# The second attention as one stream of 64 heads, its stacks of q and k built through DRAM with 96 rows

### What is the reference?

```python
x = L0_attn_Z_in                                  # (4, 256, 256)
x = x + 0.5 * _L0_ffn_ref(_layernorm(x), ...)
x = x + _L0_attn_ref(_layernorm(x), ...)
x = x + 0.5 * _L0_ffn_ref(_layernorm(x), ...)
x = x + 0.5 * _L1_ffn_ref(_layernorm(x), ...)
x = x + _L1_attn_ref(_layernorm(x), ...)          # the stage that the change touches
x = x + 0.5 * _L1_ffn_ref(_layernorm(x), ...)

def _L1_attn_ref(hidden_states, w_dkv, w_q, w_uk, w_uv, w_o):
    HIDDEN = 256
    HEADS = 16
    HEAD_DIM = HIDDEN // HEADS
    KV_DIM = 128
    SLOPE = 0.0625
    def alibi_bias(seq_len):
        i = jnp.arange(seq_len)[:, None]
        j = jnp.arange(seq_len)[None, :]
        return jnp.where(j <= i, -SLOPE * (i - j).astype(jnp.float32), -jnp.inf)
    B, S, _ = hidden_states.shape
    scale = HEAD_DIM ** (-0.5)
    c_kv = hidden_states @ w_dkv.T
    q = (hidden_states @ w_q.T).reshape(B, S, HEADS, HEAD_DIM)
    k = (c_kv @ w_uk.T).reshape(B, S, HEADS, HEAD_DIM)
    v = (c_kv @ w_uv.T).reshape(B, S, HEADS, HEAD_DIM)
    scores = jnp.einsum('bqhd,bkhd->bhqk', q, k) * scale
    scores = scores + alibi_bias(S)[None, None]
    attn = jax.nn.softmax(scores, axis=-1)
    out = jnp.einsum('bhqk,bkhd->bqhd', attn, v).reshape(B, S, HIDDEN)
    return out @ w_o.T
```

### What was edited?

The high and low parts of q and k are written to DRAM (`split_out`) and read back in the order of the stacks: both heads of a pair together, 32 rows for each part, 96 rows in all. The q stack is shared by the two heads; the k stack of each head has zeros in the rows of the other. ScalarE rounds q to fp32r (`round_q`), POOL rounds k (`round_pair`). The shift, its low part and the ALiBi rows become rows 96 to 127 of q and k, so that the transposed scores are one contraction over 128 rows and the matmul L797 is gone; the shift is turned by four transposes, not three. The evictions of v move from VectorE to ScalarE. The two loops become one loop of 64 heads, with the layer norm, transposes and projections of block 1 placed at fixed steps of it. The selection matrix and its load are gone.

```diff
+PAIRS = HEADS // 2
+PAIR = 2 * HD
+K_ROWS = 3 * PAIR
+ONE_COL = K_ROWS + 4
 GROUP = 4
-ONE_ROW, LATE_ROW = 2 * GROUP, 32
 TURN = 6
 SUM = 12
 OUT_STEPS = (27, 29, 32, 34, 36, 38)
-Z_STEP = 33
-Q_STEPS = (36, 38, 40)
+Z_HALVES = (5, 7)
+C_STEP = 9
+Q_STEPS = (11, 15)
+K_STEPS = (13, 17)
+V_STEPS = (27, 44)
+LN_STEPS = (57, 61)
+Z_STEP = 66
+HALF = PAIRS // 2
+SLOTS = 8
+AHEAD = 6
+STACKED = 16 * 9
+
 
 
...
+        qs = sb("qs", [P, SLOTS, SEQ], F32R)
+        ks = sb("ks", [P, SLOTS, 2, SEQ], F32R)
+        q_raw = sb("q_raw", [P, 2, HALF, SEQ])
+        k_raw = sb("k_raw", [P, 2, HALF, 2, SEQ])
         va = sb("va", [P, BT, HEADS, SLOT])
...
+            def write(b, m, kind):
+                hi, lo, hi_s, lo_s = ((qh, ql, qh_s, ql_s), (kh, kl, kh_s, kl_s))[kind]
+                sp.wait_ge(hi_s, 2 * b + m + 1)
+                sp.wait_ge(lo_s, 2 * b + m + 1)
+                for i, src in enumerate((hi, lo)):
+                    sp.dma_start(split_out[kind, i, b, P * m:P * (m + 1), :], src[:, m, :].bitcast(F32))\
+                      .then_inc(written_s[kind][m], 16)
+
+            def read(h):
+                n, m, i = h // 2, h % 2, h % 2
+                b, cols, rows = n // 2, slice(n % 2 * SEQ, (n % 2 + 1) * SEQ), slice(P * m, P * (m + 1))
+                if h >= 2:
+                    sp.wait_ge(pair_s, HALF * (h - 1))
+                    sp.wait_ge(q_pair_s, HALF * (h - 1))
+                sp.wait_ge(written_s[0][m], 32 * (b + 1))
+                for part, hl in enumerate((0, 1, 0)):
+                    sp.dma_start(q_raw[PAIR * part:PAIR * (part + 1), i, :, :],
+                                 split_out[0, hl, b, rows, cols].rearrange("(a r) q -> r a q", r=PAIR))\
+                      .then_inc(stack_s[i], 16)
+                sp.wait_ge(written_s[1][m], 32 * (b + 1))
+                for part, hl in enumerate((0, 0, 1)):
+                    src = split_out[1, hl, b, rows, cols].rearrange("(a e r) q -> e r a q", e=2, r=HD)
+                    for e in range(2):
+                        r = PAIR * part + HD * e
+                        sp.dma_start(k_raw[r:r + HD, i, :, e, :], src[e]).then_inc(stack_s[i], 16)
 
             load_x(0)
...
                 sp.dma_start(bias[:, :], bias_in).then_inc(sel_in_s, 16)
+                sp.dma_start(rows_raw, rows_in).then_inc(sel_in_s, 16)
+                sp.dma_start(k_raw[0:K_ROWS, :, :, :, :].rearrange("p i a e q -> p (i a e q)"),
+                             zeros_in.partition_broadcast(K_ROWS)).then_inc(zero_s, 16)
+                sp.wait_ge(zero_s, 16)
+                for m, kind in ((0, 0), (0, 1), (1, 1), (1, 0)):
+                    write(0, m, kind)
+                for h in range(4):
+                    read(h)
+                for m, kind in ((0, 0), (0, 1), (1, 0), (1, 1)):
+                    write(1, m, kind)
+                for h in range(4, 8):
+                    read(h)
...
+            def round_pair(gp):
+                h, slot = gp // HALF, gp % SLOTS
+                if gp % HALF == 0:
+                    pool.wait_ge(stack_s[h % 2], STACKED * (h // 2 + 1))
+                if gp >= SLOTS:
+                    pool.wait_ge(t_ps, 2 * (gp - SLOTS) + 2)
+                nc.gpsimd.tensor_copy(ks[0:K_ROWS, slot, :, :], k_raw[0:K_ROWS, h % 2, gp % HALF, :, :]).then_inc(pair_s, 1)
+
...
-                    else:
+                    elif st.kind != "attn1":
                         ln_scale(st.p + b + 1)
-                    if st.kind == "attn1":
-                        for hd in range(2 * HEADS * b, 2 * HEADS * (b + 1)):
+                    elif b == 0:
+                        for gp in range(HALF):
+                            round_pair(gp)
+                        ln_scale(st.p + 1)
+                        for gp in range(HALF, AHEAD):
+                            round_pair(gp)
+                        for hd in range(4 * HEADS):
+                            if hd % 2 == 0 and hd // 2 + AHEAD < 4 * PAIRS:
+                                round_pair(hd // 2 + AHEAD)
+                            if hd == LN_STEPS[0] - TURN + 1:
+                                ln_scale(st.p + 2)
                             mask(hd)
...
-                pe.wait_ge(sel_s, 1)
                 split_ready(p)
+                project_c(0)
                 project_q(0, 0)
+                project_k(0, 0)
+                pe.wait_ge(acc_s, E * f0 + U1 * st.d1 - 1)
+                project_k(0, 1)
                 project_q(0, 1)
-                project_c(0)
-                for b in range(2):
-                    stack_q(b, 0)
-                    stack_q(b, 1)
-                    if b:
-                        out_back(1, 0)
-                        out_back(1, 1)
-                    project_k(b, 0)
-                    project_k(b, 1)
-                    if b:
-                        out_turn(1, 0)
-                        out_turn(1, 1)
-                    project_v(b)
-                    if b:
-                        out_project(1, 0)
-                        out_project(1, 1)
-                    stack_k(b, 0)
-                    pe.wait_ge(v_s, b + 1)
-                    for hb in range(2 * HEADS + SUM):
-                        hd = 2 * HEADS * b + hb
-                        if hb < HEADS and hb % 2 == 0:
-                            pe.wait_ge(*q_stacks_done(b, hb // 2))
-                            pe.wait_ge(*k_stacks_done(b, hb // 2))
-                        if hb < 2 * HEADS:
-                            scores(hd)
-                        if hb < LATE:
-                            pair, kind = late_stack(hb)
-                            (stack_q if kind == "q" else stack_k)(b, pair)
-                        if hb % GROUP == 1 and GROUP < hb < 2 * HEADS + GROUP:
-                            shift_turn(hd // GROUP - 1)
-                        if TURN <= hb < 2 * HEADS + TURN:
-                            scores_t(hd - TURN)
-                        if hb % GROUP == 0 and hb >= SUM:
-                            for c in range(2):
-                                pv((hd - SUM) // GROUP, c)
-                        if hb in OUT_STEPS:
-                            i = OUT_STEPS.index(hb)
-                            (out_back, out_turn, out_project)[i % 3](2 * b, i // 3)
-                        if hb == Z_STEP and (b == 0 or st.after):
-                            pe.wait_ge(sm_s, 2 * HEADS * (b + 1))
-                            transposes(p + b + 1)
-                        if hb == Q_STEPS[0] and b == 0:
-                            split_ready(p + 1)
-                            project_q(1, 0)
-                        if hb == Q_STEPS[1] and b == 0:
-                            project_q(1, 1)
-                        if hb == Q_STEPS[2] and b == 0:
-                            project_c(1)
+                project_v(0)
+                project_v(1)
+                for s in range(4 * HEADS + SUM):
+                    if s < 4 * HEADS:
+                        scores(s)
+                    if s % GROUP == 1 and GROUP < s < 4 * HEADS + GROUP:
+                        shift_turn(s // GROUP - 1)
+                    if TURN <= s < 4 * HEADS + TURN:
+                        scores_t(s - TURN)
+                    if s % GROUP == 0 and s >= SUM:
+                        for c in range(2):
+                            pv((s - SUM) // GROUP, c)
+                    for n in range(3):
+                        if s - HEADS * n in OUT_STEPS:
+                            i = OUT_STEPS.index(s - HEADS * n)
+                            (out_back, out_turn, out_project)[i % 3](n, i // 3)
+                    if s in Z_HALVES:
+                        half_transposes(p + 1, Z_HALVES.index(s))
+                    if s == C_STEP:
+                        split_ready(p + 1)
+                        project_c(1)
+                    if s in Q_STEPS:
+                        project_q(1, Q_STEPS.index(s))
+                    if s in K_STEPS:
+                        project_k(1, K_STEPS.index(s))
+                    if s in V_STEPS:
+                        project_v(2 + V_STEPS.index(s))
+                    if s == Z_STEP and st.after:
+                        pe.wait_ge(sm_s, 4 * HEADS)
+                        transposes(p + 2)
                 if st.after != "ffn1":
                     for step in (out_back, out_turn, out_project):
                         step(3, 0)
                         step(3, 1)
...
-            def stack(bank, table, m, pair, hi, lo):
-                pe.matmul(ps[:, bank, :], sel[:, table, pair % 4, :], hi[:, m, :], start=True, stop=False)
-                pe.matmul(ps[:, bank, :], sel[:, table + 1, pair % 4, :], lo[:, m, :], start=False, stop=True)\
-                  .then_inc(st_ps, 1)
-
...
             def scores(hd):
 
-                t0, h = (hd // HEADS % 2) * SEQ, hd % HEADS
-                r0, r1 = STEP * (h % 2), STEP * (h % 2) + ROWS
+                slot, e = head(hd)
```

(233 more changed lines are left out.)

172 lines of the change are left out of this document (28 added, 144 removed).

### What does the profiler show before the change?

One profiled execution on the slowest core, in us unless ns is written; L12 is line 12 of the kernel. 1 busy time (PEld: TensorE's weight loads), 2 busy tenths in 40 slices (PEclk: granted clock), 3 DMA queues, 4 the chain that ended last, 5 costly groups with the idle time before them and its releaser, 6 DMA issues.

```text
span 631.0 us, 9323 instructions
## 1 busy us (share of the span) xinstructions
PE 580.0 (92%) x3218; PEld 470.9 (75%) x3218; DVE 422.4 (67%) x1249; ACT 250.6 (40%) x525; POOL 110.1 (17%) x163
## 2 busy tenths in 40 slices
PE   1999999999789999999996798899998999989995
PEld 1888888888568888888885687656666666658885
DVE  3677985877863557748777999764542794315986
ACT  3557434642223433335336244323433363333341
POOL 1001000110110000001006428111211032213442
PEclk9999999999789999999999798955558995558999
DMA  5322202000000000000000300000000000000001
GB/s 174 105 96 76 84 28 57 18 2 0 1 1 1 1 1 2 1 0 2 2 0 2 134 21 1 1 1 0 2 2 1 0 2 1 2 0 2 1 34 34
DMA packets 7102, 14.01 MB, mean 22 GB/s; under 512 B 1296, under 2 KB 3600, under 8 KB 6928
## 3 DMA queue, kind: packets, MB, share of 16 engines
q1 hardware_dynamic: 6000, 12.91, 6.3%
q10 hardware_dynamic: 1056, 0.51, 0.3%
HBM read 12.37 MB, written 1.05 MB: 21 GB/s over the span
## 4 chain that ended last, share of the span: by engine, by line
PE 80%; DVE 11%; issue 4%; ACT 2%; POOL 1%; DMA 1%; ACTq 1%; DVEq 0%; POOLq 0%
PE ps L498 19%; PE ps L500 18%; PE ps L499 18%; PE ps L797 4%; PE ps L814 3%; DVE gel L1293 3%; PE ps L774 3%; PE ps L802 2%; PE ps L744 2%; PE ps L786 2%; PE ps L508 2%; PE ps L772 2%; PE ps L745 1%; DVE z L1215 1%; DVE gel L1291 1%
## 5 line engine op out<-in xcount | busy, mean ns | idle before, releaser
L498 PE MATMUL ps<-zh,w0u_h 128*128 128x512 f32 x256 | 102.4, 400 | 2.5 <-issue 2.5
L500 PE MATMUL ps<-zl,w0u_h 128*128 128x512 f32 x256 | 101.8, 397 | 0.0
L499 PE MATMUL ps<-zh,w0u_l 128*128 128x512 f32 x256 | 101.5, 396 | 0.0
L945 ACT ACTIVATE gel<-ps 128x512 f32<-128x512 f32 x64 | 38.2, 597 | 104.1 <-PE ps L500 103.9
L1311 DVE TENSOR_TENSOR act<-gel,ps 128x512 f32<-128x512 f32 x64 | 43.8, 684 | 52.7 <-ACT gel L945 52.7
L498 PE MATMUL ps<-w0d_h,ah 128*128 128x256 f32 x256 | 73.3, 286 | 1.3 <-DVE al L1318 1.0
L1571 DVE CUSTOM_DVE_ANT_0 ps<-ps,bias 128x128 f32<-128x128 f32 (+1 forms) x128 | 43.1, 381 | 44.2 <-PE ps L774 43.9
L499 PE MATMUL ps<-w0d_h,al 128*128 128x256 f32 x256 | 72.4, 283 | 0.0
L500 PE MATMUL ps<-w0d_l,ah 128*128 128x256 f32 x256 | 72.4, 283 | 0.0
L1318 DVE TENSOR_TENSOR al<-act,ah 128x512 fp32r<-128x512 f32 x64 | 43.9, 686 | 23.5 <-ACT ah L951 23.2
L498 PEld LDWEIGHTS ps<-zh,w0u_h 128*128 128x128 f32 x256 | 48.7, 190 | 12.0 <-issue 2.9
(11 more groups left out here) (189 smaller groups left out, 1243.0 us busy)
## 6 DMA issues: line engine op xcount, KB each, us to landing
stage<-in_w_dram SPq DMA_DIRECT2D x16, 384.0 KB, 3.0
stage<-in_w_dram SPq DMA_DIRECT2D x8, 256.0 KB, 2.6
pbt<-in_sel_dram SPq DMA_DIRECT2D x1, 1280.0 KB, 7.3
x<-in_x_dram SPq DMA_DIRECT2D x2, 512.0 KB, 5.3
out_dram<-x SPq DMA_DIRECT2D x2, 512.0 KB, 2.9
va<-in_wa_dram SPq DMA_DIRECT2D x1, 896.0 KB, 5.0
post_b<-in_posts_dram ACTq DMA_DIRECT2D x1, 388.0 KB, 6.1
bias<-in_bias_dram SPq DMA_DIRECT2D x1, 192.0 KB, 7.8
```

What stands on the lines that cost most here:

```text
L498: pe.matmul(o, lh, rh, start=start, stop=False, **kw)
L499: pe.matmul(o, ll, rh, start=False, stop=False, **kw)
L500: return pe.matmul(o, lh, rl, start=False, stop=stop, **kw)
L945: nc.scalar.activation(gel[:, n % 2, :], ps[:, 2 * (n % 2), :], ACT.Gelu_apprx_tanh).then_inc(gelu_s, 1)
```

### How long did it take before?

| | |
|---|---|
| time, 3 runs | 636.63 us (632.98 to 636.9) |
| profiled execution | 632.82 us, its span 631.0 us |
| TensorE busy | 580.0 us (92%) |
| VectorE / ScalarE / POOL busy | 422.4 / 250.6 / 110.1 us |
| DMA | 14.01 MB, 22 GB/s over the span |
| the second attention | about 405 to 574 us of the span |
| its first loop / second loop begins | 409.80 us / 499.89 us |
| bias and maximum, VectorE L1571 | 298 ns (128 columns), 465 ns (256 columns), and 141 ns for each of two read-outs |
| exp, ScalarE L1101 | 493 ns a head |
| mask, POOL L463 | 408 ns a head |
| scores (L772, L774) and one stack (L744, L745) with the clock at 1.00, chain of waits from 503.20 us | 0.25 and 0.17, 0.43 and 0.23 us |
| a load of 384 KB / a store of 512 KB, issue to landing | 3.0 us / 2.9 us |

### What was predicted before the run?

TensorE's queue bounds the second attention: loop start 420, cold heads and projections to 461, 49 heads to 525, output and drain to 543 instead of 574 us, 31 us less. Predicted 606 us, range 583 to 657 us.

### Did it help?

Faster: a run takes 8.0% less time than it did.

The changed kernel takes 584.79 us (median of 4 runs, 581.63 to 585.49); the kernel before, beside it, 634.81 us. The ratio is 0.9202, with a 95% interval of 0.915 to 0.9255: faster by 50.0 us. The forecast was 606 us, with 583 to 657 as its range; the result lies 1.8 us above the lower end.

What follows compares the result with a forecast made beforehand.

Steps and rivals of the forecast that it cites:

- TensorE's queue sets the end, and the clock decides between 606 and 653 us: Second attention: TensorE busy without a gap; 606 us if the clock rises, about 653 us if it stays at 0.50.
- The trip through DRAM leaves TensorE idle about 10 us, the heads start at 420 us: Before the loop of heads: the stacks' round trip through DRAM idles TensorE about 10 us; loop start 420 us.
- A cold start of some 15 heads, then the dense projections of block 1 raise the clock, to 461 us: Loop start: 15 heads at 2.1 us and 10 us of cold projections, from 420 to 461 us.
- Once it is up, the taller stacks hold the clock: Rest of the head loop: stacks of 96 and 128 rows keep the raised clock, heads at 1.3 us.
- 49 heads at 1.3 us, and output work of 12 us beside them: After the cold start: 49 heads at 1.3 us to 525 us, then output work 12 and drain 6 to 543.
- Without overlap a head costs 2.08 us at the low clock: Heads on 96 and 128 rows: scores 1.44, product with v 1.44/4, transposes about 0.28 us, against 1.61 before.
- The forecast of 653 us: Strongest opposing case: clock stays at 0.50, 15 to 20 us slower; slower by over 1% given chance 0.3.
- 64 heads at 0.47 us: Second attention, opposing case at clock 0.50: heads cost 30 us more in all.
- VectorE is near the limit at the high clock: Heads at full clock: TensorE about 1.2 us, VectorE 1.05 us plus shifts, say 1.3 us with POOL's rounding beside it.

### Why was the prediction right, and where it was mis-sized?

**Main cause.** The larger part of the gain of 50 us is TensorE's clock in the second attention, and there the clock follows the height of the matmuls, the number of rows that they contract. With the changed kernel left as it is, but its score products contracted over 64 rows in place of 96 and 128 (same columns, order and transfers; exp scaled by 0, so that its values stay finite), the clock stayed at 0.50 up to 528 us, through most of the loop, and the kernel took 634.58 us: 49.8 us more than the 584.79 us of the change, and what the kernel before takes (634.81 us) within the spread of the runs. The scale of exp isn't what did it: with the products cut to 32 and 64 rows and exp left alone the clock was as low (0.855 over the span, against 0.859). With 80 rows the kernel took 598.82 us.

The other part is removed work. The time at the low clock follows from span and mean clock (twice the share missing from 1.00, times the span): 141 us in the kernel before, 55 in the changed one, 91 with 80 rows, 178 with 64 rows, and 106 in the kernel before with its contractions filled up to 64 rows. From 80 rows to the changed kernel 36 us less at the low clock shorten the span by 13.3 us, and the filling-up has 35 us less and 13.5 us. At that rate the 86 us that the change has less are worth about 33 of the 47 us between the spans, and some 14 us are left for the rest (no stacks, no shift matmul, one loop, less the 9.7 us by which the heads start later). This is an estimate from single traces. It also says why the run with 64 rows is as slow as the kernel before: it spends 37 us more at the low clock. Heads at the same clock cost nearly the same in both designs: four of them took 6.44 us in the kernel before and 6.49 us with 64 rows at 0.50, and 4.26 us in the kernel before and 4.06 us in the changed one at 1.00.

That it is height and not the new schedule or other data is shown by the kernel before: with its contractions of 48 and 33 rows filled up to 64 by rows that add zero it took 617.0 us, 17 us less (ratio 0.9732, 0.9651 to 0.9813). Its first loop ran at 0.50 and needed 6.44 us for four heads; its second ran at 1.00 and needed 4.27 us, where the unfilled one fell to 0.50 after 21 us.

The Trainium skill, "TensorE: Matmul & The Clock Gate", section "What's actually happening", has the clock set by how busy TensorE has been recently. By the busy column alone that isn't what decides here: TensorE was busy 38.52 of 39.00 us at 0.50 in the kernel before, and 5.83 of 10.00 us at 0.99 in the changed one. The measurement decides: with the height alone changed, the clock changed.

Point by point:

- *TensorE's queue sets the end, and the clock decides between 606 and 653 us.* Right in kind. Both ends were seen, each about 20 us below the forecast: 584.79 us with the clock mostly at 1.00, and 634.58 us with it mostly at 0.50, when the score products were cut to 64 rows.
- *The trip through DRAM leaves TensorE idle about 10 us, the heads start at 420 us.* Right: TensorE stood still for 9.64 us, up to 419.5 us, and the heads start 9.7 us later than before. From 410 to 416 us the DMA engines moved 227 to 380 GB/s, and the clock fell to 0.50.
- *A cold start of some 15 heads, then the dense projections of block 1 raise the clock, to 461 us.* The end came out right by luck: at 459.6 us the product with v of the fourth group of four heads began. The way there was wrong, and so was the trigger. The clock was back at about 429.5 us, ahead of the first projection at 434.5 us; what ran there were the tall score products and transposes. The stretch was long nevertheless because TensorE was idle for about 10 of the 40 us from 420 to 460, waiting for other engines, where the forecast had it busy at the low clock.
- *Once it is up, the taller stacks hold the clock.* Right: from 444 to 530 us it read 1.00. With 80 rows it fell again several times, and with 64 rows it stayed at 0.50 up to 528 us.
- *49 heads at 1.3 us, and output work of 12 us beside them.* This is the term that was too high. A group of four heads without other work took 4.06 us, 1.02 us a head. From the fourth product with v (459.6 us) to the last (521.0 us) 48 heads took 61.4 us, 1.28 us each with the output work inside, where the forecast had 76 us. So 1.3 us a head was right with the output work of three of the four sequences already inside, and the 12 us on top counted it twice. From the last product with v to the next layer (529.5 us) it was 8.5 us, where the forecast had 6.
- *Without overlap a head costs 2.08 us at the low clock.* This step failed. It took 0.40 + 0.32 us for a pass of scores (two matmuls) from a place where each pass stood between full-height stacks, and held that for the price of the columns. Part of it is the price of the change of height: with the products cut to 32 and 64 rows, a change at each product, a head's four matmuls took 1.44 us and the kernel 648.1 us; with 64 rows for both, a pass took 0.11 + 0.32 us next to another pass and 0.73 us between the product with v and the transposes, and the kernel took 634.58 us. At the low clock four heads then took 6.49 us (467.37 to 473.86 us, from one product with v to the next), 1.62 us a head and not 2.08, against 6.44 us in the kernel before, which had the overlap and the shift matmul: the lost overlap cost nothing on balance. The forecast of 653 us had 30 us from this term, 64 heads at 0.47 us. The run with 64 rows came out 18 us below 653; which of the sum's other terms were too low wasn't measured.
- *VectorE is near the limit at the high clock.* Right: 8.89 of 10 us busy from 460 to 470 us. POOL's rounding, 612 ns a pair, was no limit: POOL was busy 5.94 of those 10 us.

The predicted median was 21 us high. Of this 12 us are the stretch after the cold start (69.9 us measured to the next layer, 82 forecast), above all the output work on top of 1.3 us a head. Another 1 us is the cold start. The rest lies in where the sum began. The stage of the kernel before ended at 576.8 us and not at 574, 3 us more, and the steps were read from an execution of 632.82 us but taken off a median of 636.63, 4 us more.

### What carries over to other kernels?

Where TensorE is fully busy and the granted clock reads 0.50, look at the height of its matmuls before anything is taken away. Filling short contractions up with zero rows costs no columns, and here it was worth 17 us by itself; cutting the changed kernel's products from 96 and 128 rows back to 64 cost it the whole 50 us. Before a pass is priced from a row, see what stood beside it: a pass of 64 rows took 0.43 us next to another one, and 0.73 us between the product with v and the transposes. And an edit that looks like pure work removal can move the clock, so read PEclk by stretch in every run before a saving is put down to the work.

### What did the runs show that was not expected?

- The same work of a head ran at either clock. With 64 rows in the kernel before, the first loop fell to 0.50 within 2 us of its start and held it, and the second held 1.00. Both began at 1.00. Why the first fell wasn't isolated; TensorE had paused for 2.06 and 1.04 us ahead of it. What raises the clock again wasn't isolated either: in the changed kernel it rose at 429.5 us, when TensorE had run tall products and transposes without a gap since 425.6 us.
- Leaving out one 33-row matmul a head (384 columns) from the kernel before saved 31 us (633.12 to 601.97 us), most of it by the clock: from 430 to 450 us it was at 1.00, where it had been at 0.50. At 1.00 four heads took 3.90 us without that matmul and 4.26 us with it, about 6 us for 64 heads by estimate.
- A change between 32 and 64 rows costs 0.22 us of loader idle each time at the clock of 0.50, and one between 64 rows and the 128 rows of the transposes 0.22 or 0.33 us; between 80 or 96 rows and 128 it costs none. The product with v, which fills 32 columns at a time, has the loader idle ahead of it and behind it at every height (0.22 and 0.38 us with 80 rows).
